# One of sixteen product tiles, in every fourth step, moves from ScalarE to GpSimd, and two normalisations become multiply-add

## The edit

GpSimd makes the last of the four bxT tiles in steps 1, 5, 9 and so on (16 of 64), put into its stream three steps ahead, as u times B plus 0.0; ScalarE makes the other three. xln of chunks 1 to 3 and xs of all chunks are computed as x times a scale plus an offset, in place of (x minus mean) times a scale; small products on GpSimd make the offsets (nmr and nms). ScalarE's bT and uT wait on GpSimd's count of tiles.

```diff
@@ -19,6 +19,7 @@
 N_BXT, N_BX, N_DA, N_H, N_HC, N_XC, N_SRES = 4, 3, 6, 4, 4, 3, 3
 N_CREP, PER_CREP = 2, 4
 LAG = 4
+AHEAD = 3
 NORMS = NCH + 3
 NORM1, NORM2, NORM3 = range(NCH, NORMS)
 
...
@@ -28,6 +29,16 @@
     return max(0, i - NCH + 1)
 
 
+
+
+def by_pool(s):
+
+    return s % 4 == 1 and 0 <= s < STEPS
+
+
+def pooled(s):
+
+    return sum(by_pool(i) for i in range(s + 1))
 
 
 def by_vector(s):
...
@@ -187,6 +198,7 @@
         mv = [sb(f"mv{i}", [128, TJ, 2]) for i in range(NORMS)]
         ve = [sb(f"ve{i}", [128, 2, TJ]) for i in range(NORMS)]
         rstd = [sb(f"rstd{i}", [128, 2, TJ]) for i in range(NORMS)]
+        nmr = [ve[i][:, 1, :] for i in range(NCH)]
 
 
         crep = sb("crep", [128, N_CREP, PER_CREP, CT])
...
@@ -210,6 +222,7 @@
         grow = sb("grow", [128, TJ])
         mrs = sb("mrs", [128, TJ])
         shift = sb("shift", [128, TJ])
+        nms = sb("nms", [128, TJ])
         kb = sb("kb", [128, H, 1 + CT])
         yg = sb("yg", [128, H, CT])
         tgi = sb("tgi", [128, H, CT])
...
@@ -389,6 +402,11 @@
                 n = 2 if i == NORM2 else 1
                 nc.gpsimd.tensor_tensor(rstd[i][:, 0:n, j0:j1], ve[i][:, 0:n, j0:j1], halves[:, 0:n, j0:j1],
                                         ALU.pow).then_inc(s_rstd[norm_place(i)], 1)
+                if 1 <= i < NCH:
+                    pool.wait_ge(s_rstd[0], i + 1)
+                    nc.gpsimd.tensor_tensor(nmr[i][:, :], mv[i][:, :, 0], rstd[i][:, 0, :], ALU.mult).then_inc(s_nmr, 1)
+                    pool.wait_ge(s_nmr, 2 * i - 1)
+                    nc.gpsimd.tensor_scalar(nmr[i][:, :], nmr[i][:, :], -1.0, None, ALU.mult).then_inc(s_nmr, 1)
 
             def stage1(p, now):
                 c, j0, j1 = S1_PARTS[p]
...
@@ -397,11 +415,11 @@
                     for i in range(NCH):
                         inverse_std(i, i)
                 if "xln" in now and c:
-                    pool.wait_ge(s_rstd[0], c + 1)
+                    pool.wait_ge(s_nmr, 2 * c)
                     pool.wait_ge(s_xlnp, p)
                     for j in range(j0, j1):
-                        last = nc.gpsimd.tensor_scalar(xln[:, j, :], xt[:, c, j, :], mv[c][:, j, 0:1], rstd[c][:, 0, j:j + 1],
-                                                       ALU.subtract, ALU.mult)
+                        last = nc.gpsimd.tensor_scalar(xln[:, j, :], xt[:, c, j, :], rstd[c][:, 0, j:j + 1],
+                                                       nmr[c][:, j:j + 1], ALU.mult, ALU.add)
                     last.then_inc(s_xln, 1)
                 if "xb" in now and j1 == TJ:
                     pool.wait_ge(s_xln, p + 1)
...
@@ -440,13 +458,16 @@
                     nc.gpsimd.tensor_tensor(inrm[:, j0:j1], nrme[:, j0:j1], halves[:, 2, j0:j1], ALU.pow).then_inc(s_inrm, 1)
                     pool.wait_ge(s_inrm, p + 1)
                     nc.gpsimd.tensor_tensor(sxs[:, j0:j1], inrm[:, j0:j1], rstd[NORM2][:, 0, j0:j1], ALU.mult).then_inc(s_sxs, 1)
+                    pool.wait_ge(s_shift, p + 1)
+                    nc.gpsimd.tensor_tensor(nms[:, j0:j1], inrm[:, j0:j1], shift[:, j0:j1], ALU.mult).then_inc(s_nms, 1)
                 if "xs" in now:
                     pool.wait_ge(s_sxs, p + 1)
+                    pool.wait_ge(s_nms, p + 1)
                     for j in range(j0, j1):
                         if j == j0:
                             pool.wait_ge(s_xsp, p)
-                        nc.gpsimd.tensor_scalar(xs[:, j, :], xt[:, c, j, :], mv[NORM2][:, j, 0:1], sxs[:, j:j + 1],
-                                                ALU.subtract, ALU.mult).then_inc(s_xs, 1)
+                        nc.gpsimd.tensor_scalar(xs[:, j, :], xt[:, c, j, :], sxs[:, j:j + 1], nms[:, j:j + 1],
+                                                ALU.mult, ALU.add).then_inc(s_xs, 1)
                 if "base" in now:
                     pool.wait_ge(s_xs, TJ * c + j1)
                     pool.wait_ge(s_grow, p + 1)
...
@@ -465,6 +486,15 @@
                                                 ALU.add).then_inc(s_k[h], 1)
 
             def step(s, half):
+                a = s + AHEAD
+                if half == 0 and by_pool(a):
+                    ca, n = a // NS, a % NS
+                    pool.wait_ge(s_uT, 2 * (ca + 1))
+                    pool.wait_ge(s_bT, s1_through(ca))
+                    if a >= N_BXT:
+                        pool.wait_ge(bx_ready, 2 * (a - N_BXT) + 2)
+                    nc.gpsimd.tensor_scalar(bxT[:, a % N_BXT, TJ - 1, :], uT[:, ca % 2, TJ - 1, :],
+                                            bT[:, ca % 2, TJ - 1, n:n + 1], 0.0, ALU.mult, ALU.add).then_inc(bxP_done, 1)
                 if half == 1 and 0 <= s < STEPS and not by_vector(s):
                     c, n = s // NS, s % NS
                     pool.wait_ge(scan_done, 2 * s + 2)
...
@@ -562,7 +592,7 @@
                 if "bT" in now:
                     act.wait_ge(s_bTp, p + 1)
                     if c >= 2:
-                        act.wait_ge(bxT_done, NS * (c - 1))
+                        act.wait_ge(bxP_done, pooled(NS * (c - 1) - 1))
                     columns = tiles(plan["1", p, "bTp"][:, 0:(j1 - j0) * 3 * NS], 3 * NS)
                     nc.scalar.activation(bT[:, par, j0:j1], columns[:, :, NS:2 * NS], ACT.Copy).then_inc(s_bT, 1)
                 for h in range(H):
...
@@ -653,7 +683,7 @@
                     act.wait_ge(s_bT, s1_through(c))
                     if t >= N_BXT:
                         act.wait_ge(bx_ready, 2 * (t - N_BXT) + 2)
-                    for j in range(TJ):
+                    for j in range(TJ - by_pool(s)):
                         last = nc.scalar.activation(bxT[:, t % N_BXT, j, :], uT[:, par, j, :], ACT.Copy,
                                                     scale=bT[:, par, j, n:n + 1])
                     last.then_inc(bxT_done, 1)
...
@@ -1103,6 +1133,8 @@
                 if half == 0 and 0 <= s < STEPS:
                     t = s
                     pe.wait_ge(bxT_done, t + 1)
+                    if by_pool(t):
+                        pe.wait_ge(bxP_done, pooled(t))
                     for h in range(H):
                         bank = claim(bx[(2 * t + h) % N_BX], (scan_done, 2 * s + h + 1))
                         turn(bank, bxT[:, t % N_BXT, :, h * 128:(h + 1) * 128], bx_ready)
```

More of the change, by code:

```diff
@@ L256, in build @@
         s_rstd = [sem(f"s_rstd{i}") for i in range(4)]
-        (s_xln, s_xb, s_xlnp, s_front, s_xlnT, s_tx, s_xc, s_tr, s_sres, s_projp, s_pj, s_bTp, s_bT, s_scr, s_e,
+        (s_nmr, s_xln, s_xb, s_xlnp, s_front, s_xlnT, s_tx, s_xc, s_tr, s_sres, s_projp, s_pj, s_bTp, s_bT, s_scr, s_e,
          s_ln, s_c1, s_soft, s_delta, s_u, s_uTp, s_uT) = (
-            sem(n) for n in ("s_xln s_xb s_xlnp s_front s_xlnT s_tx s_xc s_tr s_sres s_projp s_pj s_bTp s_bT s_scr s_e "
+            sem(n) for n in ("s_nmr s_xln s_xb s_xlnp s_front s_xlnT s_tx s_xc s_tr s_sres s_projp s_pj s_bTp s_bT s_scr s_e "
                              "s_ln s_c1 s_soft s_delta s_u s_uTp s_uT").split())
@@ L268, in build @@
         crep_in = [sem(f"crep_in{q}") for q in range(N_CREP)]
-        bxT_done, bx_ready, dA_done, scan_done, carried, hc_done, hcv_done, red_done = (
-            sem(n) for n in "bxT_done bx_ready dA_done scan_done carried hc_done hcv_done red_done".split())
+        bxT_done, bxP_done, bx_ready, dA_done, scan_done, carried, hc_done, hcv_done, red_done = (
+            sem(n) for n in "bxT_done bxP_done bx_ready dA_done scan_done carried hc_done hcv_done red_done".split())
         (s_yev, s_yp, s_yd, s_yg, s_opp, s_x1, s_x1p, s_x1T, s_f1, s_x2, s_var, s_nrm, s_nrme, s_inrm, s_sxs, s_xs,
-         s_grow, s_mrs, s_shift, s_base, s_xsp, s_xsT, s_kz, s_kc, s_wop, s_x3, s_x3p, s_x3T, s_f2, s_x4, s_out) = (
+         s_grow, s_mrs, s_shift, s_base, s_xsp, s_xsT, s_kz, s_kc, s_wop, s_x3, s_x3p, s_x3T, s_f2, s_x4, s_nms, s_out) = (
             sem(n) for n in ("s_yev s_yp s_yd s_yg s_opp s_x1 s_x1p s_x1T s_f1 s_x2 s_var s_nrm s_nrme s_inrm s_sxs "
-                             "s_xs s_grow s_mrs s_shift s_base s_xsp s_xsT s_kz s_kc s_wop s_x3 s_x3p s_x3T s_f2 s_x4 s_out").split())
+                             "s_xs s_grow s_mrs s_shift s_base s_xsp s_xsT s_kz s_kc s_wop s_x3 s_x3p s_x3T s_f2 s_x4 s_nms s_out").split())
         s_kp, s_gip, s_gop, s_up, s_tk, s_tgi, s_tgo, s_k, s_w1, s_w2, s_s2, s_yb = (
```

## The program it belongs to

```python
def _layernorm(x, axis=-1, eps=1e-05):
    m = jnp.mean(x, axis=axis, keepdims=True)
    v = jnp.var(x, axis=axis, keepdims=True)
    return (x - m) / jnp.sqrt(v + eps)
...
        xc = jax.nn.silu(xc)
        proj = xc @ x_proj_w + x_proj_b
        d_raw, Bm, Cm = jnp.split(proj, 3, axis=-1)
        delta = jax.nn.softplus(d_raw @ dt_proj_w + dt_proj_b)
        A = -jnp.exp(A_log)
        dA = jnp.exp(delta[..., None] * A)
        dBx = (delta * xc)[..., None] * Bm[:, :, None, :]
        def step(h, inp):
            dA_t, dBx_t, c_t = inp
            h = dA_t * h + dBx_t
            y = jnp.einsum('bdn,bn->bd', h, c_t)
            return (h, y)
...
        norm = jnp.linalg.norm(x, axis=-1, keepdims=True) * D ** (-0.5)
        xn = rms_scale * x / (norm + EPS) * split_scale
...
    x = x + _L0_attn_a_ref(_layernorm(x, axis=-1), L0_attn_a_in_proj_w, L0_attn_a_in_proj_b, L0_attn_a_conv_w, L0_attn_a_conv_b, L0_attn_a_x_proj_w, L0_attn_a_x_proj_b, L0_attn_a_dt_proj_w, L0_attn_a_dt_proj_b, L0_attn_a_A_log, L0_attn_a_D_skip, L0_attn_a_out_proj_w, L0_attn_a_out_proj_b)
    x = x + _L0_ffn_ref(_layernorm(x, axis=-1), L0_ffn_weight)
    x = x + _L0_attn_b_ref(_layernorm(x, axis=-1), L0_attn_b_rms_scale, L0_attn_b_split_scale, L0_attn_b_W_K, L0_attn_b_W_ugg, L0_attn_b_W_out)
    x = x + _L0_ffn_ref(_layernorm(x, axis=-1), L0_ffn_weight)
```

## Where the time went without the edit

| | |
|---|---|
| median of 3 runs | 366.54 us (366.4 to 366.56) |
| the profiled execution | 364.67 us, span 362.9 us |
| mean granted TensorE clock | 0.907 |
| busy PE / DVE / ACT / POOL | 281.8 / 271.2 / 268.7 / 248.5 us |

### Its profile

How to read it: one execution, slowest core, us unless ns; L and a number is a source line. 1 busy time by engine, 2 the same in 40 slices (tenths; PEclk the granted TensorE clock), 3 DMA queues, 4 the chain that set the end, 5 groups by cost and what they waited for, 6 DMA issues and landing times.

```text
span 362.9 us, 5287 instructions
## 1 busy us (share of the span) xinstructions
PE 281.8 (78%) x1672; PEld 218.8 (60%) x1672; DVE 271.2 (75%) x446; ACT 268.7 (74%) x537; POOL 248.5 (68%) x211
## 2 busy tenths in 40 slices
PE   5976796847996893698997796499685957887594
PEld 5644563637764583685665595487465945667383
DVE  3557588548679587794499889989799995997065
ACT  2168998779999899839999699699985995131140
POOL 2136465459979559899975669999756799618822
PEclk9698698688999898789999989789998999999788
DMA  7306003030022030300230200303202060000101
GB/s 213 101 5 237 1 0 116 2 123 0 4 116 116 2 116 0 126 0 2 116 116 0 101 20 0 123 2 116 116 4 116 2 173 2 0 0 3 29 0 31
DMA packets 8910, 21.27 MB, mean 59 GB/s; under 512 B 1258, under 2 KB 6356, under 8 KB 6836
## 3 DMA queue, kind: packets, MB, share of 16 engines
q1 hardware_dynamic: 8596, 20.16, 15.6%
q10 hardware_dynamic: 288, 0.79, 0.6%
HBM read 19.63 MB, written 1.31 MB: 58 GB/s over the span
## 4 chain that ended last, share of the span: by engine, by line
PE 25%; ACT 17%; DVE 12%; issue 10%; POOL 3%; DVEq 0%; ACTq 0%; POOLq 0%
ACT bxT L657 8%; PE bx L949 7%; ACT dA L667 5%; PE yT L1121 5%; PE side L1050 4%; DVE hst L919 4%; PE side L962 2%; PE side L968 2%; DVE st L728 1%; DVE delta L797 1%; DVE tgi L866 1%; PE bx L1050 1%; PE side L993 1%; POOL rstd L390 1%; DVE yg L819 1%
## 5 line engine op out<-in xcount | busy, mean ns | idle before, releaser
L475 POOL TENSOR_TENSOR hC<-hst,crep 128x1024 f32<-128x1024 f32 x62 | 151.1, 2451 | 59.2 <-DVE hst L919 43.3
L657 ACT ACTIVATE bxT<-uT,bT 128x256 f32<-128x256 f32 x256 | 108.5, 497 | 0.1
L949 PE MATMUL bx<-ident,bxT 128*128 128x128 f32 x512 | 76.2, 294 | 34.4 <-DVE hst L919 18.8
L949 PEld LDWEIGHTS bx<-ident,bxT 128*128 128x128 f32 x512 | 63.6, 151 | 53.3 <-ACT bxT L657 21.2
L919 DVE TENSOR_TENSOR_SCAN hst<-dA,carry,bx 128x512 f32<-128x512 f32 x64 | 77.8, 1263 | 21.1 <-PE bx L949 16.9
L919 DVE TENSOR_TENSOR_SCAN hst<-dA,bx 128x512 f32<-128x512 f32 x64 | 75.2, 1207 | 19.0 <-PE bx L949 12.6
L667 ACT ACTIVATE dA<-delta,aneg 128x512 f32<-128x512 f32 x128 | 84.7, 711 | 0.0
L1121 PE MATMUL yT<-ident,hC 128*128 128x128 f32 x512 | 72.2, 289 | 0.0
L1121 PEld LDWEIGHTS yT<-ident,hC 128*128 128x128 f32 x512 | 63.3, 150 | 7.8 <-issue 6.6
L1050 PE MATMUL side<-xT,wkg 128*128 128x512 f32 (+1 forms) x62 | 28.6, 567 | 2.1 <-ACT xT L602 1.3
L993 PE MATMUL side<-xlnT,wtap 128*128 128x512 f32 (+1 forms) x64 | 28.3, 581 | 0.5 <-ACT xlnT L518 0.5
(11 more groups left out here) (170 smaller groups left out, 412.4 us busy)
## 6 DMA issues: line engine op xcount, KB each, us to landing
crep<-bc_scr SPq DMA_DIRECT2D x16, 1024.0 KB, 4.5
xt<-in_L_attn_a_x_dram SPq DMA_DIRECT2D x4, 256.0 KB, 3.9
out_dram<-xt SPq DMA_DIRECT2D x3, 256.0 KB, 6.0
crep<-in_L_attn_a_conv_w_dram ACTq DMA_DIRECT2D x1, 512.0 KB
wkg<-in_L_attn_b_W_ugg_dram SPq DMA_DIRECT2D x1, 384.0 KB, 3.9
win<-_L_attn_a_in_proj_w_dram ACTq DMA_DIRECT2D x1, 256.0 KB, 3.6
out_dram<-xt SPq DMA_DIRECT2D x2, 128.0 KB, 2.5
bc_scr<-pj SPq DMA_DIRECT2D x3, 64.0 KB, 4.6
```

What stands on the lines that cost most here:

```text
L475: nc.gpsimd.tensor_tensor(hC[:, s % N_HC], hst[:, s % N_H], crep[:, q % N_CREP, s % PER_CREP, :].unsqueeze(1).broadcast_to([128, H, CT]), ...
L657: last = nc.scalar.activation(bxT[:, t % N_BXT, j, :], uT[:, par, j, :], ACT.Copy, scale=bT[:, par, j, n:n + 1])
L949: last = nc.tensor.transpose(bank[:, j * 128:(j + 1) * 128], src[:, j, :], ident[:, :])
```

## On the chip

Faster: a run takes 3.0% less time than it did.

The kernel after took 355.93 us (median of 4 runs, 353.57 to 358.01) against 366.55 us; the ratio is 0.9698, 95% interval 0.9631 to 0.9765. So it is 10.6 us faster, where 3.9 us were forecast. Run again beside the kernel before it took 355.26 us (353.23 to 356.9) against 365.22 us, ratio 0.9747 (0.9693 to 0.9800).

A forecast was written before the change was run, and what follows sets the result against it. No one engine was taken to bound the middle's scan steps; the bound moves from stretch to stretch. Gains of 1.9 + 1 + 1 = 3.9 us from 366.54 us gave 362.6 us, between 359.0 and 366.3 us.

The forecast's parts named there:

- ScalarE's relief: Scan steps: one bxT piece in sixteen leaves ScalarE, 8 us of its work, about 1.9 us of it on the chain.
- the drain: Behind the last scan step: four shorter xs pieces save 0.9 to 1.4 us, less 0.2 us for a product: 1 us.
- the middle of GpSimd's stream: Middle scan steps: earlier, shorter xln and xs blocks let GpSimd return to its products sooner: 1 us.
- TensorE should find it ready nearly always: Pooled scan steps: GpSimd's piece, behind hC of step a-4, comes ahead of TensorE's turn a; no separate size.
- GpSimd's costs: GpSimd's stream: pieces add 8 to 9 us, small products 2 us, shorter xln and xs return 9.8 us; sum about level.
- The rival: Pooled steps: pieces at xln's rate, over 2 us each, make TensorE wait; kernel takes 371 us; chance of slower 0.11.

## Looking back

### Why the prediction was right and wrong

The direction was right; the size was not. 10.1 to 10.6 us were gained, 3.9 us forecast, as a sum of three terms: 1.9 us for ScalarE's relief, 1 us for the drain, 1 us for the middle of GpSimd's stream.

**The main cause.** The two halves of the change need each other. The tiles moved to GpSimd alone gained 1.9 ± 0.7 us, multiply-add alone 3.3 ± 0.8 us, and both 10.1 ± 0.8 us: 5.0 ± 1.4 us more than the sum. At the same granted clock (an estimate from all runs' times and clocks, 1.6 us for 0.01 of mean clock) the three are 0.5, 2.0 and 7.4 us, and the surplus is 4.9 ± 1.0 us. Two effects of GpSimd's long subtract-multiply blocks are seen, each hiding a part of what the relief of ScalarE gives.

One is the late tile. A tile on GpSimd is only worth its place if it is ready when TensorE comes to turn it (transpose it into PSUM for the scan). Behind the long blocks it was late in two of 16 steps: in step 29 TensorE stood 2.9 us and in step 45 1.7 us; with the blocks short it stood 0.6 us in step 29, and in one of two profiles 0.9 us in step 45. With the long blocks kept and the tiles left out altogether, so that none can be late, the kernel gained 3.7 ± 0.8 us in place of 1.9 ± 0.7; at the same clock 2.7 in place of 0.5, a difference of 2.3 ± 0.7 us. With the short blocks it made no difference whether GpSimd made the tiles or nobody did (355.26 and 355.17 us; gains of 7.4 and 7.3 us at the same clock).

The other is the products hC behind those blocks. With the tiles left out, multiply-add added 4.8 ± 0.8 us, without the relief of ScalarE 3.3 ± 0.8: 1.6 ± 1.1 us more by means, 2.5 ± 0.8 us more at the same clock. The one place seen is the scan of step 30, which waited 1.72 us for such a product with the long blocks and came 0.7 us sooner with the short ones. That this makes up the whole of it is not shown.

**The relief of ScalarE, forecast at 1.9 us, was the term that failed.** It was 1/16 of the tiles' share of the chain of waits. In company with the short blocks it measured 7.0 ± 0.9 us by means and 5.1 ± 0.7 us at the same clock, where ScalarE's stream became shorter by 16 x 0.40 = 6.4 us. A share of one chain tells where that chain ran, and here it did not tell what a shorter stream is worth where several engines arrive close together: ScalarE was busy for 39.2 of the 40 us from 80 to 120 us of the trace before, and its copies and activations for the stages can come sooner too when its tiles are fewer. Where in the kernel the 5 us arise is not shown; ahead of step 29, counted from step 24, TensorE's turn came 1.7 us sooner with the tiles left out, and 1.3 of these go with the clock, since a kernel with the relief missing and the clock full there had it 1.3 us sooner too. The other 2 us of the 7.0 go with the mean granted clock, and whether the relief raises that is open.

**"TensorE should find it ready nearly always"** held by count: 15 and 14 of 16 tiles stood ready in the two profiles of the whole change, and 14 with the tiles alone. What the argument left out is that blocks of xs and xln stand in the same stream, so that the few late tiles, and with them what the relief gives, depend on the length of these blocks. The prediction added the two as separate terms.

**GpSimd's middle, 1 us,** is nothing by itself: with the multiply-add alone the lead over the trace before stood at 2.4 us from step 8 to step 48. It counts only in company. xln's part of it in the finished kernel is 2.9 ± 0.8 us by means and 1.2 ± 0.8 us at the same clock, so its size is open.

**GpSimd's costs** were near: the tile took 0.599 us (0.494 forecast from a row of that shape), xs 0.447 us (0.44 to 0.58), xln 0.847 us (0.58). Fourteen of the tiles took 0.47 to 0.50 us and two 1.45 and 1.48 us, beside instructions of VectorE; in two of the three chunks two of xln's four instructions took 1.4 us beside VectorE's delta and u. The 1.109 us of xln before, from which the forecast took its saving, were in part such waits and not the form: undisturbed, both xln and xs took 0.79 us. The sum stayed level, 250.1 us busy against 248.5 us. The rival, a tile at the old mean of xln with over 2 us each and 371 us in all, did not occur.

**The drain**, forecast at 1 us, held: behind the last scan step, from the first xs piece to what follows the last are 2.3 us for 3.9 us before, and the whole change gains 1.6 to 1.7 us there, with TensorE at half clock for 3.4 us of it in place of 6.8; multiply-add alone, with 6.8 us at half clock as before, gains 1.1 us. With xs changed alone the kernel was 2.2 ± 0.6 us faster, and its trace gained nothing up to the last scan and 2.7 us behind it.

**The start** had no term. In the pair of traces 1.5 us of lead stood at the first scan, 1.0 us of it from VectorE's xc, which no longer ran beside GpSimd's bias add (0.69 us for 1.65). With the small products alone the kernel gained 1.0 ± 1.1 us, and with xs alone xc took 0.69 us too while the trace had no lead at the first scan; so this is not shown to last over runs.

### What to carry to other kernels

When work is moved to another engine, look at what stands ahead of it in that engine's stream at the place where the consumer wants it, and shorten that first. Where three engines arrive at a step together, measure the halves of a change in company, each taken out of the whole; each put in alone here showed 1.9 and 3.3 us of 10. To find what the moved work costs its new engine, leave it out altogether and compare. When effects are a few us, set the granted clocks of the runs beside their times: here 2.8 of 10.1 us go with the clock.

### What the runs showed of the hardware

**On GpSimd the time of a two-step scalar instruction depends on its form.** On 128x128 float32 subtract-multiply took 0.79 us and multiply-add 0.44 us, both with two scalars from tiles and nothing beside them; multiply-add with a constant 0.0 took 0.47 us on 128x256, again with nothing beside it.

**One and the same kernel moves by some us with TensorE's clock.** The two profiles of the whole change had spans of 356.3 and 353.0 us at mean granted clocks of 0.904 and 0.923. In two stretches of the first (columns: window, us, then busy us of PE, PEld, DVE, ACT and POOL, granted clock, DMA):

```profile
86.80:90.20 3.40, 3.40 (x19) 3.40 (x17) 2.71 (x4) 2.44 (x7) 3.32 (x3) 0.50 0.00 0
117.50:120.90 3.40, 3.40 (x11) 1.77 (x11) 2.43 (x2) 3.40 (x8) 2.25 (x1) 0.50 0.00 0
```

and of the second:

```profile
86.80:90.20 3.40, 3.40 (x33) 3.40 (x32) 3.31 (x6) 2.32 (x7) 3.32 (x3) 1.00 0.00 0
117.50:120.90 3.40, 2.88 (x19) 1.82 (x17) 2.11 (x3) 3.40 (x8) 1.67 (x2) 1.00 0.00 0
```

At 0.50, which is 1.2 GHz, TensorE got through 19 matmuls where at 1.00, 2.4 GHz, it did 33. By step 24 the second profile was 3.4 us ahead, and it kept 3.3 us to the end. So part of what a single pair of traces shows is the clock. It does not make the gain of the whole, but carries part of it: at 0.904 against 0.907 the profiled runs took 358.0 and 364.7 us, 6.7 us apart where the means of all runs are 10.1 us apart at 0.911 against 0.894. Of the traces without the relief of ScalarE, three of four had a stretch at the low level that began between 153 and 156 us; of the six with it none had. Whether the relief keeps the clock up there or this was chance was not tested.
